# Layer 2's edge network moved into layer 0 of a four-layer graph network, its result kept in DRAM

**Trace summary.** One profiled execution on the slowest core, in us unless ns is written; L12 is line 12 of the kernel. 1 busy time (PEld: TensorE's weight loads), 2 busy tenths in 40 slices (PEclk: granted clock), 3 DMA queues, 4 the chain that ended last, 5 costly groups with the idle time before them and its releaser, 6 DMA issues.

```text
span 2801.0 us, 48575 instructions
## 1 busy us (share of the span) xinstructions
PE 2432.5 (87%) x9372; PEld 1405.3 (50%) x9372; DVE 1993.5 (71%) x5444; ACT 1288.9 (46%) x3445; POOL 1464.5 (52%) x1459
## 2 busy tenths in 40 slices
PE   1977728888759999989987999999999995999987
PEld 1566612222236666544445777777777782333333
DVE  6599924444499999932125999999999975666647
ACT  1588800000056565531336777777777770111105
POOL 4777777777576666610021333333333315777742
PEclk9999969999979999999997999999999997999999
DMA  8422257777767777720003544444444415777761
GB/s 309 114 64 62 61 179 210 208 208 209 169 192 217 217 216 216 202 40 0 0 9 106 136 121 133 128 125 128 128 132 123 132 60 185 205 206 206 207 130 60
DMA packets 213287, 402.83 MB, mean 144 GB/s; under 512 B 99056, under 2 KB 100720, under 8 KB 213104
## 3 DMA queue, kind: packets, MB, share of 16 engines
q0 software_dynamic: 100352, 312.57, 39.9%
q1 hardware_dynamic: 107104, 79.54, 10.0%
q10 hardware_dynamic: 5776, 10.11, 1.0%
HBM read 337.74 MB, written 43.25 MB: 136 GB/s over the span
## 4 chain that ended last, share of the span: by engine, by line
PE 57%; DMA 11%; DVE 8%; issue 5%; DVEq 2%; ACT 2%; POOL 1%; SPq 0%; POOLq 0%; ACTq 0%
PE bank L1019 12%; PE bank L1224 9%; PE bank L1226 7%; DMA gath<-projected,idx 5%; DMA gath<-nodes,idx 4%; PE bank L1111 4%; PE bank L1098 4%; PE bank L1079 4%; PE bank L1196 2%; PE bank L1197 2%; PE bank L1184 2%; PE bank L1228 2%; DVE msg L1526 2%; PE bank L1053 2%; PE bank L1286 1%
## 5 line engine op out<-in xcount | busy, mean ns | idle before, releaser
L454 POOL DMA_INDIRECT gath<-nodes,idx x864 | 848.0, 981 | 727.7 <-issue 216.6
L1019 PE MATMUL bank<-gath,small 128*128 128x512 f32 x576 | 312.4, 639 | 104.5 <-DMA gath<-projected,idx 84.3
L809 ACT ACTIVATE scaled<-wbuf,slot 128x128 f32<-128x128 f32 x1152 | 364.4, 387 | 0.0
L1452 DVE TENSOR_TENSOR acc<-acc,bank 128x512 f32 x288 | 196.8, 683 | 217.0 <-PE bank L1019 216.7
L1019 PE MATMUL bank<-gath,wbuf 128*128 128x512 f32 x576 | 294.7, 619 | 49.7 <-DVE wbuf L1431 25.9
L441 POOL DMA_INDIRECT slots_by_dst<-stage_d,drow x256 | 271.3, 1060 | 115.2 <-issue 76.1
L454 POOL DMA_INDIRECT gath<-projected,idx x288 | 274.0, 951 | 88.9 <-PE bank L1019 56.6
L1226 PEld LDWEIGHTS bank<-prod,scaled 128*128 128x128 f32 x1728 | 238.1, 191 | 138.2 <-issue 138.2
L1224 PE MATMUL bank<-prod,scaled 128*128 128x512 f32 x576 | 294.5, 593 | 0.0
L1019 PEld LDWEIGHTS bank<-gath,small 128*128 128x128 f32 x576 | 88.6, 190 | 327.6 <-issue 231.2
L1226 PE MATMUL bank<-prod,scaled 128*128 128x128 f32 x1728 | 239.2, 275 | 0.0
(11 more groups left out here) (231 smaller groups left out, 4689.4 us busy)
## 6 DMA issues: line engine op xcount, KB each, us to landing
gath<-nodes,idx POOLq DMA_INDIRECT x864, 3.6
slots_by_dst<-pad_d SPq DMA_DIRECT2D x1, 11520.0 KB, 35.1
acc<-slots_by_dst SPq DMA_DIRECT2D x36, 320.0 KB, 3.1
last_parts<-last_hi SPq DMA_DIRECT2D x72, 128.0 KB
last_parts<-last_lo SPq DMA_DIRECT2D x72, 128.0 KB
stage_d<-in_edge_attr SPq DMA_DIRECT2D x32, 256.0 KB
nodes<-gath SPq DMA_DIRECT2D x32, 256.0 KB, 2.0
gath<-projected,idx POOLq DMA_INDIRECT x288, 3.7
```

What stands on the lines that cost most here:

```text
L454: pool.indirect_dma_start(gath[k][:, :], None, source, bass.IndirectOffsetOnAxis(ap=idx[:, h, k:k + 1], axis=0))\
L809: nc.scalar.activation(scaled[j % 4][:, m, :], oh2[:, k, :], ACT.Copy, scale=y[:, m:m + 1])\
L1019: nc.tensor.matmul(bank[j // 2 % 4][:, :], oh[:, k, :], gath[k][:, :], start=j % 2 == 0, stop=j % 2 == 1)\
L1452: v.tensor_tensor(at, at, bank[j // 2 % 4][:, :], ALU.add).then_inc(sem(f"L{L}_acc"), 1)
```

**Timings so far.**

| | before |
|---|---|
| median of 3 runs | 2809.38 us (2803.42 to 2812.36) |
| the profiled execution | 2803.46 us, span 2801.0 us |
| TensorE matmul busy | 2432.5 us (87%) |
| VectorE busy | 1993.5 us (71%) |
| ScalarE busy | 1288.9 us (46%) |
| GpSimd busy | 1464.5 us (52%) |
| DMA, mean over the span | 402.83 MB, 144 GB/s |
| chain that ended last | PE 57%, DMA 11%, DVE 8%, issue 5% |

**Task.**

```python
# layer 0: sum of weighted projected rows per source node
h = jnp.einsum('nf,ef->ne', x, weight)
out = jax.ops.segment_sum(vals[:, None] * h[col], row, num_segments=2048)   # row = src, col = dst
...
# layer 2: a network on 8 numbers of each edge gives the weights of the messages
h = edge_feats                                     # 32768 x 8
for W in (W_mlp1, W_mlp2, W_mlp3):                 # 8x64, 64x64, 64x64
    h = SILU_2MOM * jax.nn.silu(h @ W / jnp.sqrt(jnp.float32(W.shape[0])))
tpw = h @ W_mlp4 / jnp.sqrt(jnp.float32(W_mlp4.shape[0]))     # 64x512
w1, w2, w3, w4 = jnp.split(tpw, 4, axis=-1)
s0, s1 = x0[sender], x1[sender]
p1 = w1 * s0 * y0
p2 = (w2 * s0)[:, :, None] * y1[:, None, :]
p3 = w3[:, :, None] * s1 * y0[:, None, :]
p4 = w4 * jnp.einsum('eum,em->eu', s1, y1) / SQRT3
# then sums by receiver, and two linear maps
```

**Patch.** The first three layers of the network for halves 0 to 33 of 36 are computed during layer 0's sum: SyncE loads the chunk of slots by dst, TensorE, ScalarE and VectorE do a half in eight tiles of layer 0, and four DMAs a half store the two parts to a DRAM tensor (hidden_d) in stacked form. The last two halves are done before layer 2's loop. In that loop one DMA a half loads the stacked parts. Layer 0's slots are padded to 128 per bin instead of 256, so there are 272 tiles instead of 288, and each tile's PSUM bank is added into acc by itself, where before two tiles were summed in PSUM.

```diff
-G_ALL = 16 * ST // H8
+ST0 = E // P + NT
+TURNS0 = ST0 // U
+HALVES = ST // H8
+HALVES0 = 2 * TURNS0
...
+        hidden_d = nc.dram_tensor("hidden_2", [HALVES, P, 2, D], F32, kind="Internal").ap()
...
+            def load_chunk(H, h):
+                wait(sp, sem("mlp_ef"), H - 1)
+                gate(sp)
+                sp.dma_start(chunk[:, h], slots_d_v[:, bass.ds(H * H8, H8), :]).then_inc(sem(f"chunk{h}"), 16)
+
+            def store_hidden(H):
+                sp.wait_ge(sem("mlp_low"), H + 1)
+                gate(sp)
+                for e in range(2):
+                    for r, part in enumerate((last_hi, last_lo)):
+                        sp.dma_start(hidden_d[bass.ds(H, 1), 64 * r:64 * r + 64, e, :], part[64 * e:64 * e + 64, :].bitcast(F32))\
+                            .then_inc(sem("mlp_st"), 16)
+
+            load_chunk(0, 0)
+            load_chunk(1, 1)
+
+            def hidden0(i):
+                for h in range(2):
+                    if not isinstance(i, int) or i < TURNS0 - 1:
+                        load_chunk(i * 2 + h + 2, h)
+                    store_hidden(i * 2 + h)
+
+            turns(sp, TURNS0, hidden0)
+            sp.wait_ge(sem("mlp_ef"), HALVES0)
...
             def stack2(i):
                 for h in range(2):
                     H = i * 2 + h
-                    sp.wait_ge(sem("L2_low"), H + 1)
-                    gate(sp)
-
                     wait(sp, sem("L2_w"), (H - 1) * H8)
                     gate(sp)
-                    for e in range(2):
-                        for r, part in enumerate((last_hi, last_lo)):
-                            sp.dma_start(last_parts[h][e][64 * r:64 * r + 64, :].bitcast(F32),
-                                         part[64 * e:64 * e + 64, :].bitcast(F32))\
-                                .then_inc(sem(f"L2_stack{h}"), 16)
-
-            turns(sp, TURNS, stack2)
+                    sp.dma_start(last_parts[h][:, :, :].bitcast(F32), hidden_d[bass.ds(H, 1), :, :, :])\
+                        .then_inc(sem(f"L2_stack{h}"), 16)
+
+            sp.wait_ge(sem("mlp_st"), 64 * HALVES0)
+            stack2(0)
+            for H in range(HALVES0, HALVES):
+                store_hidden(H)
+            sp.wait_ge(sem("mlp_st"), 64 * HALVES)
+            with sp.Fori(1, TURNS - 1) as i:
+                stack2(i)
+            stack2(TURNS - 1)
...
+            def dense_ef(i, hh):
+                at_h = ahead(i, hh, 2, TURNS0)
+                if at_h is None:
+                    return
+                turn, h, H = at_h
+                act.wait_ge(sem(f"chunk{h}"), turn * 16 + 16)
+                wait(act, sem("mlp_tr"), H)
+                nc.scalar.activation(ef_rows.rearrange("p (t c) -> p t c", t=H8), chunk[:, h, :, EA:ROW], ACT.Copy)\
+                    .then_inc(sem("mlp_ef"), 1)
+
+            def turned_ef(of, H):
+                act.wait_ge(sem("mlp_tr"), H + 1)
+                wait(act, sem("mlp_z"), H * 3 - 2)
+                nc.scalar.activation(of.efT, bank[7][:, 0:P], ACT.Copy).then_inc(sem("mlp_efT"), 1)
+
+            def hidden(of, H, k):
+                act.wait_ge(sem("mlp_z"), H * 3 + k + 1)
+                if k == 2:
+
+                    wait(act, sem("mlp_low"), H)
+                nc.scalar.activation((of.hid[0], of.hid[1], of.last)[k], bank[6][:, :], ACT.Silu, scale=C1 if k == 0 else C2)\
+                    .then_inc(sem("mlp_h"), 1)
+                if k == 2:
+
+                    wait(act, sem("mlp_st"), H * 64)
+                    act.wait_ge(sem("mlp_h"), H * 3 + 3)
+                    nc.scalar.activation(last_hi[:, :], of.last, ACT.Copy).then_inc(sem("mlp_high"), 1)
+
             act.wait_ge(sem("s_slots0"), 3)
 
-            def idx0(i):
+            def idx0(i, hh):
+                at_h = ahead(i, hh, 2, TURNS0)
+                if at_h is None:
+                    return
+                _, h, H = at_h
+
+                wait(act, sem("L0_seg"), (H - 1) * H8)
+                wait(act, sem("L0_oh"), (H - 1) * H8)
+                nc.scalar.activation(slot0[:, h], slots0[:, bass.ds(H * H8, H8), :], ACT.Copy)
+                nc.scalar.activation(idx[:, h], slots0[:, bass.ds(H * H8, H8), 0], ACT.Copy).then_inc(sem("L0_idx"), 1)
+
+            idx0(0, 0)
+            idx0(0, 1)
+            dense_ef(0, 0)
+
+            def edges0(i):
                 for h in range(2):
                     H = i * 2 + h
-
-                    wait(act, sem("L0_seg"), (H - 1) * H8)
-                    wait(act, sem("L0_oh"), (H - 1) * H8)
-                    nc.scalar.activation(slot0[:, h], slots0[:, bass.ds(H * H8, H8), :], ACT.Copy)
-                    nc.scalar.activation(idx[:, h], slots0[:, bass.ds(H * H8, H8), 0], ACT.Copy).then_inc(sem("L0_idx"), 1)
-
-            turns(act, TURNS, idx0)
+                    turned_ef(early, H)
+                    dense_ef(i, h + 1)
+                    for k in range(3):
+                        hidden(early, H, k)
+                    idx0(i, h + 2)
+
+            turns(act, TURNS0, edges0)
...
-                    if j % H8 == 1:
-                        attributes2(i, j // H8 + 2)
-                        hidden2(i, j // H8 + 1, 2)
-                    if j % H8 == 3:
-                        turned2(i, j // H8 + 2)
-                    if j % H8 in (5, 7):
-                        hidden2(i, j // H8 + 2, j % H8 // 2 - 2)
...
+            def turn_ef(H, rows):
+                wait(pe, sem("mlp_efT"), H)
+                nc.tensor.transpose(bank[7][:, 0:P], rows, ident[:, :]).then_inc(sem("mlp_tr"), 1)
+
+            def layer(of, H, k):
+
+                wait(pe, sem("mlp_h"), H * 3 + k)
+                if k == 0:
+                    pe.wait_ge(sem("mlp_efT"), H + 1)
+                    for j in range(4):
+                        ins = nc.tensor.matmul(bank[6][:, P * j:P * j + P], of.m1[:, j, :], of.efT, start=True, stop=True)
+                else:
+                    ins = nc.tensor.matmul(bank[6][:, :], (of.m2, of.m3)[k - 1], of.hid[k - 1], start=True, stop=True)
+                ins.then_inc(sem("mlp_z"), 1)
+
+            def mlp0(i, j):
+                h, k = divmod(j, H8)
+                if k == 0:
+                    pe.wait_ge(sem("mlp_ef"), i * 2 + h + 1)
+                    turn_ef(i * 2 + h, ef_rows)
+                if k in (1, 3, 5):
+                    layer(early, i * 2 + h, k // 2)
...
+                        if L == 0:
+                            wait(pe, sem("L0_acc"), T - 3)
+                            nc.tensor.matmul(bank[j % 4][:, :], oh[:, k, :], gath[k][:, :], start=True, stop=True)\
+                                .then_inc(sem("L0_seg"), 1)
+                            continue
...
+            for H in range(HALVES0, HALVES):
+                turn_ef(H, small[:, H * H8:H * H8 + H8, :].rearrange("p t c -> p (t c)"))
+                for k in range(3):
+                    layer(late, H, k)
...
-                pe.wait_ge(sem(f"L2_stack{h}"), turn * 64 + 64)
+                pe.wait_ge(sem(f"L2_stack{h}"), turn * 16 + 16)
                 wait(pe, sem("L2_prod"), T - 1)
-                slots = last_parts[h][k % 2][:, P * (k // 2):P * (k // 2) + P]
+                slots = last_parts[h][:, k % 2, P * (k // 2):P * (k // 2) + P]
...
-                    if j % H8 == 0:
-                        layer2(i, j // H8 + 1, 2)
-                    if j % H8 == 2:
-                        turn2(i, j // H8 + 2)
-                    if j % H8 in (4, 6):
-                        layer2(i, j // H8 + 2, j % H8 // 2 - 2)
...
+                size, shift = ((GROUP, 8), (P, 7))[turn]
+                groups = (NG, ST0)[turn]
...
-                    v.tensor_scalar(of_tile[j % 4][:, :], iota[:, :], tile_f[:, bass.ds(t, 1)], None, ALU.is_equal)
+                    v.tensor_scalar(of_tile[j % 4][:, :], iota[:, 0:ST0], tile_f[:, bass.ds(t, 1)], None, ALU.is_equal)
...
+            def low(of, H):
+                dve.wait_ge(sem("mlp_high"), H + 1)
+                v.tensor_tensor(last_lo[:, :], of.last, last_hi[:, :], ALU.subtract).then_inc(sem("mlp_low"), 1)
+
+            def low0(i, j):
+                if j % H8 == 7:
+                    low(early, i * 2 + j // H8)
...
+                        if L == 0:
+                            dve.wait_ge(sem("L0_seg"), T + 1)
+                            wait(dve, sem("L0_acc"), T)
+                            at = acc_n[:, bass.ds(regs[j], 1), :]
+                            v.tensor_tensor(at, at, bank[j % 4][:, :], ALU.add).then_inc(sem("L0_acc"), 1)
+                            continue
...
-                    if j % H8 == 2:
-                        low2(i, j // H8 + 1)
```

More of the change, by code:

```diff
@@ L153, in build @@
         count = acc[:, 4096:8192].rearrange("p (b t) -> p b t", b=NT)
-        slots0 = acc[:, 8192:8192 + 4 * ST].rearrange("p (t c) -> p t c", c=4)
+        slots0 = acc[:, 8192:8192 + 4 * ST0].rearrange("p (t c) -> p t c", c=4)
         acc_n = acc[:, 0:NT * D].rearrange("p (n d) -> p n d", d=D)
```

(141 more changed lines are left out.)

96 lines of the change are left out of this document (33 added, 63 removed).

**Outcome.** The kernel now needs 2.5% less time.

| | before | after |
|---|---|---|
| median | 2808.45 us (2803.42 to 2812.36, 4 runs) | 2737.14 us (2734.49 to 2740.82, 4 runs) |
| ratio | | 0.9748, 95% interval 0.9728 to 0.9768 |
| the profiled execution | 2803.46 us, span 2801.0 us | 2740.82 us, span 2738.9 us |
| TensorE, VectorE, GpSimd busy | 87%, 71%, 52% | 87%, 76%, 53% |
| bytes moved | 402.83 MB | 428.78 MB |

The kernel became 71.3 us faster. They are cut at the first and last starts of the matmuls that bound them.

A forecast was written before the change was run, and what follows sets the result against it. It took TensorE, with VectorE close behind, to bound layer 2's loop, and gathers to pace layer 0's sum. Layer 2's 48 us gain less 17 (12 in layer 0, 5 for the first chunk) is 31 us less: 2778 us, range 2748 to 2812.

The forecast's parts named there:

- In layer 2 the gain ends at VectorE's work.: Layer 2's edge loop: relieved of TensorE work, it speeds up only to VectorE's work, about 2.35 us a tile.
- 48 us, after something taken off for handshakes.: Layer 2's edge loop: 288 tiles times 0.2 us, less some handshakes, gains 48 us.
- Layer 0 at 1.4 us a tile, 381 us.: Layer 0's sum with the network in it: 272 tiles at 1.4 us, 381 us, 12 us more than before.
- The gathers' 1.25 us a tile: Layer 0's sum: paced by the gathers, GpSimd issuing about one in 1.25 us.
- at most 1.5: Layer 0's sum: TensorE needs at most 1.09 + 0.41 = 1.5 us a tile, less when work is dense.
- The 1.27 us for DMA: Layer 0's sum: DMA engines asked for 1.27 us a tile, at the bytes that 209 GB/s and 0.72 imply.
- the queueing that was charged: Layer 0's sum: gathers, TensorE and DMA all near their limit, so queueing shows; 1.4 us a tile expected.
- Sixteen tiles fewer are worth 20 us.: Layer 0's sum: sixteen fewer tiles, at 1.28 us a tile, save 20 us.
- Five us more at the start, for the first chunk.: Start of layer 0: the first chunk must be loaded after the scatter, costing another 5 us.
- Layer 2's start stays about even.: Start of layer 2: its time stays about even.
- The way to the other side: Layer 0: DMA traffic or in-order network steps stall TensorE to 1.6 us a tile, 435 us; kernel about 2828; slower 0.13.

**Why the prediction was wrong.**

The prediction was 31 us less (2778 us, 2748 to 2812); measured were 71.3 us less (2737.14). Faster was right; two sizes were off, one of them by far.

- **Main cause of the outcome.** Layer 2's edge loop went from 729.6 to 670.7 us, because the network's first three layers left TensorE's stream there. Layer 0's sum took them in for about 5 us and itself lost 16 tiles, so that it went from 369.0 to 349.6 us. With the network moved alone the kernel took 2767.30 us (47.6 less), with the padding alone 2790.38 us (24.6 less); the two add to 72.2.
- **"In layer 2 the gain ends at VectorE's work."** Right. After the change VectorE works almost without a pause (5.5 us idle in 500; 4.63 us from one pair of tiles to the next). With a matmul of each tile left out of TensorE the loop stayed at 670.7 us; with half of VectorE's additions left out it fell to 636.1.
- **"48 us, after something taken off for handshakes."** Too small; the loop gained 58.9. The pace read from the idle times, 2.35 us a tile, was good (2.33 measured); the deduction for handshakes had no row behind it. None of VectorE's 5.5 us of idle time in 500 was a wait for TensorE, which by the code computes a tile's weights two tiles ahead. That 288 tiles times 0.2 us give 58 us without the deduction is in part luck: the pace before was taken as 600 / 234 = 2.56 us a tile, and over the whole loop it was 2.53 (729.6 / 288). From 2.53 to 2.35 would be 53 us.
- **"Layer 0 at 1.4 us a tile, 381 us."** This is the step that failed. It took 1.285 us a tile and 349.6 us, so layer 0 gave back 19.4 us where the prediction charged 12. The gathers' 1.25 us a tile was right, and for TensorE "at most 1.5" turned out to be 1.24. The 1.27 us for DMA was reckoned as if the busy share grew in step with the bytes, and it does not: at 289 GB/s the share was 0.88, which by the same reckoning makes 1.12 us a tile; how full the DMA engines really were stays open. What did not happen is the queueing that was charged on top of the gathers' and the DMA's demands, about 0.12 us a tile. Without the network the same 272 tiles took 344.9 us, so the network cost 4.7 us (4 to 8 over three kernels with this layer 0) where some 36 were charged (381 less the 344.9). With 288 tiles in layer 0 it cost 15.1 us (384.1 against 369.0), still less than half of the charge. Eight gather buffers, and a network whose steps lie two tiles apart, probably absorb the jitter; no run varied them. TensorE's upper bound came from busy time that counts pipeline tails: it read 1.09 us a tile for matmuls that pack more closely when TensorE need not wait.
- **"Sixteen tiles fewer are worth 20 us."** Right in kind; with the padding alone the sum fell by 24.1 us, from 369.0 to 344.9, 1.5 us a tile and not 1.28; the end of the sum, slow in the kernel before (147 GB/s in its last 30 us), probably gave the rest.
- **"Five us more at the start, for the first chunk."** The size came out (+4.5), the reason mostly not: with the padding alone, and no chunk to load, the first matmul came at 402.2 us, too, behind a scatter that ended later. A loss of 5.7 us lay elsewhere, behind layer 0's sum, where layer 1's first chunks are loaded only after the last stores.
- **"Layer 2's start stays about even."** It did: layer 1's dense part with the preparation of layer 2 went from 331.2 to 334.7 us. But the two halves of the network that stay there cost about 13.7 us: with all 36 halves in layer 0 the same stretch took 321.0 us.
- **The way to the other side** (layer 0 held at 1.6 us a tile) was nearer than the result shows. With the network's matmuls doubled the sum took 422.1 us and the kernel 2811.93; with its stores doubled 404.6 us and 2798.73, the greater part of that because TensorE's in-order stream waited for ScalarE, which waited for the stores to land (TensorE idle for 52.4 us in the sum instead of 11.6). The change filled the room in layer 0 almost exactly.

**What to carry to other kernels.**

Move work out of a stage that an engine bounds into one that something else paces (here the issue of gathers) and reckon the receiving stage as the largest of its engines' demands; charge for queueing only what a buffer count or a single-buffered tile in the chain gives reason for. Such a chain was there, through the one tile that ScalarE may overwrite only when its stores have landed: as built it held TensorE for 0.5 us in the whole sum, with twice the stores for 50.9. In the stage that is relieved, look for the next engine by its idle time: VectorE's idle 32.8 us in 600 and the 20.5 us of subtraction taken from it made 8.9%, and the loop gained 8.1%. Afterwards, relieving each of two engines that are both 99% busy tells in two runs which one holds the other.

**What the runs showed of the hardware.**

- The DMA share is not proportional to the bytes: 0.73 at 205 GB/s, 0.88 at 283 in the two kernels' layer 0, and still 0.88 when the stores were doubled, at 283 GB/s. Single slices of 6.25 us in that last kernel came to 359 GB/s.
- Gathers of tiles that hold only pads were slow. With 16 such tiles added, the stretch of 44 us at the end of the sum ran at 170 GB/s with a share of 0.93, against 289 GB/s at 0.88 in its middle. The kernel before, with no network there, ended its sum in the same way: 147 GB/s at 0.93 in the last 30 us. By the kernel's code every pad asks for the same row; that this is the cause was argued and not tested.
- VectorE starts an instruction before the one ahead has ended: in layer 2's loop after the change an operation of 0.29 us, started at 1813.40, is followed by the next at 1813.59. Means times counts overstate its load (the means of a tile's seven operations there sum to 2.98 us, at a pace of 2.33), and the distance between starts is what counts.
